# Ten context buffers in the first attention, and the ternary weights prepared in the second layer's scores stage

## The reference, cut to what the change touches

Four layers, each an attention and a feed-forward part, act on 64 sequences of 64 tokens of width 256. The change touches the first attention, the scores of the second layer's attention, and the third layer's ternary feed-forward part.

## Time and profile before

| what | us |
|---|---|
| measured, median of 3 | 2753.65 |
| the profiled execution's own time | 2742.11 |
| its span in the profile | 2739.9 |
| TensorE busy (matmul) | 2027.1 (74%) |
| VectorE busy | 1698.5 (62%) |
| GpSimd busy | 1171.9 (43%) |
| ScalarE busy | 955.9 (35%) |
| mean granted TensorE clock | 0.867 |

### The profile page before, as it was taken

How to read it: one execution, slowest core, us unless ns; L and a number is a source line. 1 busy time by engine, 2 the same in 40 slices (tenths; PEclk the granted TensorE clock), 3 DMA queues, 4 the chain that set the end, 5 groups by cost and what they waited for, 6 DMA issues and landing times. The chain is left out here.

```text
span 2739.9 us, 48536 instructions
## 1 busy us (share of the span) xinstructions
PE 2027.1 (74%) x16978; PEld 1516.2 (55%) x17010; DVE 1698.5 (62%) x3610; ACT 955.9 (35%) x2479; POOL 1171.9 (43%) x1481
## 2 busy tenths in 40 slices
PE   6776945644978167777777569859999999648995
PEld 5565835413856156666666346644656565336774
DVE  5543479415464978888888544547788887443335
ACT  3332211111433233334333222224666666422331
POOL 3331000354233745555555222335778787254331
PEclk8776975566989589999999789987999999869998
DMA  4225000353046200000000000014444443222336
GB/s 134 69 69 177 31 16 1 120 136 118 5 130 107 83 1 0 0 0 0 0 0 0 32 1 1 1 25 110 110 97 103 101 110 69 72 74 83 105 109 213
DMA packets 147087, 179.13 MB, mean 65 GB/s; under 512 B 30940, under 2 KB 128396, under 8 KB 142284
## 3 DMA queue, kind: packets, MB, share of 16 engines
q1 hardware_dynamic: 137084, 154.71, 21.3%
q0 software_dynamic: 9808, 21.93, 2.7%
HBM read 117.20 MB, written 58.79 MB: 64 GB/s over the span
## 5 line engine op out<-in xcount | busy, mean ns | idle before, releaser
L2525 DVE TENSOR_REDUCE mx<-bank 128x2 f32<-128x512 f32 x512 | 320.9, 679 | 98.6 <-PE bank L2387 98.4
L2491 ACT ACTIVATE e<-bank 128x512 f32<-128x512 f32 x512 | 269.7, 605 | 142.9 <-PE bank L2407 142.8
L2319 POOL TENSOR_TENSOR es<-e 128x256 f32<-128x256 f32 x384 | 271.4, 729 | 98.7 <-ACT e L2491 98.0
L2387 PE MATMUL bank<-k,q 72*128 72x256 bf16 x1024 | 205.1, 285 | 36.9 <-DMA k<-k_parts 36.7
L1680 POOL TENSOR_TENSOR q_l<-q_l,rot_l 64x1024 f32<-64x1024 f32 x64 | 150.7, 2355 | 182.1 <-DVE rot_l L1824 182.1
L2407 PE MATMUL bank<-q,k 74*128 74x256 bf16 x1024 | 197.2, 276 | 5.9 <-DMA q<-rows 3.5
L1721 PE MATMUL bank<-wvo,rd_l 128*128 128x256 f32 x512 | 120.7, 389 | 37.2 <-ACT rd_l L1779 37.2
L2387 PEld LDWEIGHTS bank<-k,q 72*128 72x128 bf16 x1024 | 92.7, 100 | 99.0 <-issue 51.0
L2424 PE MATMUL bank<-e,val 128*32 128x256 f32 x2048 | 142.9, 398 | 3.1 <-ACT nd L2486 0.7
L1699 PE MATMUL bank<-qcT,wq_abs 96*128 96x128 f32 x1024 | 125.2, 281 | 11.2 <-ACT qcT L1749 11.2
L2894 PE MATMUL bank<-w,hT 88*128 (+1 forms) x412 | 113.3, 399 | 24.6 <-ACT hT L2919 24.5
(11 more groups left out here) (452 smaller groups left out, 5272.5 us busy)
## 6 DMA issues: line engine op xcount, KB each, us to landing
q<-q_parts SPq DMA_DIRECT2D x32, 576.0 KB
k<-k_parts SPq DMA_DIRECT2D x96, 192.0 KB
got<-rows SPq DMA_DIRECT2D x71, 128.5 KB, 2.1
rows<-no_row SPq DMA_DIRECT2D x1, 9088.0 KB, 42.5
moe_rows<-zero_b SPq DMA_DIRECT2D x16, 512.0 KB, 5.8
w<-in_e0w SPq DMA_DIRECT2D x16, 512.0 KB, 3.9
moe_in<-moe_rows SPq DMA_DIRECT2D x16, 512.0 KB, 8.8
parts_y<-y SPq DMA_DIRECT2D x32, 256.0 KB, 4.6
```

The lines of the kernel that those rows point to most:

```text
L2319: nc.gpsimd.tensor_tensor(es[:, n, :], e[:, n, 0, :], e[:, n, 1, :], ALU.add).then_inc(s["sum_ready"], 1)
L2387: last = nc.tensor.matmul(scores(r)[:, qt * D:(qt + 1) * D], q[0:R, b, h * D + qt * P:h * D + qt * P + P], k[0:R, b, h * D:(h + 1) * D], s ...
L2491: nc.scalar.activation(e[:, slot(i, r), :, :].rearrange("p k n -> p (k n)"), scoresT(r)[:, :], ACT.Exp).then_inc(s["exp_ready"], 1)
L2525: v.tensor_reduce(mx[:, a.n, 0, at:at + 2], scores(r)[:, :].rearrange("p (a n) -> p a n", a=2), AX.X, ALU.max, negate=True).then_inc(s["ma ...
```

```diff
-        CTX, LEAD, KR, R, CH = 6, 3, 4, 3, 4
+        CTX, LEAD, KR, R, CH = 10, 3, 4, 3, 4
...
         wg = sb("wg_c", [P, DK, D]); xn = sb("xn_c", [P, WIDE, D]); xT = sb("xT_c", [P, WIDE, DK, P])
         zeros = sb("zeros_c", [P, P]); padded = sb("padded", [S, H1, 3 * S])
         s = open_sems(nc, ctx, "c_weights c_zero xn_ready feat_ready feat_copied gate_ready gate_copied used_ready "
-                      "sum_done c_chain padded_ready mixT_ready")
+                      "sum_done c_chain padded_ready mixT_ready q_loaded q_zero q_sums q_total q_chain")
+        raw12 = sb("raw12", [P, 2, DK * HID2]); raw3 = sb("raw3", [P, FT2, D]); ones = sb("ones_q", [P, P])
+        below = sb("below_q", [P, FT2 * D]); abs_sums = sb("abs_sums", [P, 3]); inv = sb("inv_q", [P, 3])
         block = ctx.enter_context(nc.Block())
+        magnitude = c.bank[4][:, 0:3]
         total = c.bank[7][0:S, 0:H1 * S]
+
+        MEASURED = 2
         def feat(j): return c.bank[j][:, 0:D]
         def gate(j): return c.bank[j][:, D:2 * D]
...
         @block.sync
         def _(sp):
             sp.dma_start(wg[:, :, :], c.d["wg"].rearrange("(k p) n -> p k n", p=P)).then_inc(s["c_weights"], 16)
+            for n, name in enumerate(("t1", "t2")):
+                sp.dma_start(raw12[:, n, :].rearrange("p (k n) -> p k n", k=DK),
+                             c.d[name].rearrange("(k p) n -> p k n", p=P)).then_inc(s["q_loaded"], 16)
+            full = HID2 // P
+            sp.dma_start(raw3[:, 0:full, :], c.d["t3"][0:full * P, :].rearrange("(k p) n -> p k n", p=P)).then_inc(s["q_loaded"], 16)
+            sp.wait_ge(s["q_zero"], 1)
+            sp.dma_start(raw3[0:HID2 - full * P, full, :], c.d["t3"][full * P:HID2, :]).then_inc(s["q_loaded"], 16)
+            sp.wait_ge(s["q_loaded"], 64)
         @block.gpsimd
         def _(pool):
             give_credit(pool, s, "xn_ready feat_ready feat_copied gate_ready gate_copied used_ready", WIDE // CREDIT)
             nc.gpsimd.memset(zeros[:, :], 0.0).then_inc(s["c_zero"], 1)
+            nc.gpsimd.memset(raw3[:, FT2 - 1, :], 0.0).then_inc(s["q_zero"], 1)
+            nc.gpsimd.memset(ones[:, :], 1.0).then_inc(s["q_zero"], 1)
             nc.gpsimd.memset(padded[:, :, :], 0.0).then_inc(s["c_zero"], 1)
         @block.tensor
...
                                                     c.gramT[:, h, bass.ds(t * P + 64 * b, S)],
                                                     start=False, stop=False, skip_group_check=True)
                     last.then_inc(s["used_ready"], 1)
+                if i == MEASURED + 1:
+                    pe.wait_ge(s["q_zero"], 2)
+                    pe.wait_ge(s["q_sums"], 3)
+                    nc.tensor.matmul(magnitude, ones[:, :], abs_sums[:, :], start=True, stop=True).then_inc(s["q_total"], 1)
             nc.tensor.matmul(total, zeros[:, 0:S], zeros[:, :], start=False, stop=True,
                              skip_group_check=True).then_inc(s["sum_done"], 1)
...
         @block.vector
         def _(dve):
+            v = nc.vector
+            qch = Chain(dve, s["q_chain"])
+
+            def magnitudes():
+                dve.wait_ge(s["q_loaded"], 64)
+                for n in range(2):
+                    v.tensor_reduce(abs_sums[:, n:n + 1], raw12[:, n, :], AX.X, ALU.add,
+                                    apply_absolute_value=True).then_inc(s["q_sums"], 1)
+                v.tensor_reduce(abs_sums[:, 2:3], raw3[:, :, :], AX.XY, ALU.add,
+                                apply_absolute_value=True).then_inc(s["q_sums"], 1)
+
+            def scales():
+                dve.wait_ge(s["q_total"], 1)
+                qch.link(v.tensor_scalar(inv[:, :], magnitude, 1.0 / (HID2 * D), EPS2, ALU.mult, ALU.add))
+                qch.link(v.reciprocal(inv[:, :], inv[:, :]))
+
+            def quantize(n):
+                src = raw12[:, n, :] if n < 2 else raw3[:, :, :].rearrange("p a b -> p (a b)")
+                dst = c.w12[:, n, :] if n < 2 else c.w3[:, :, :].rearrange("p a b -> p (a b)")
+                low = below[:, 0:DK * HID2 if n < 2 else FT2 * D]
+                qch.link(v.tensor_scalar(low, src, inv[:, n:n + 1], -0.5, ALU.mult, ALU.is_lt))
+                qch.link(v.tensor_scalar(src, src, inv[:, n:n + 1], 0.5, ALU.mult, ALU.is_gt))
+                qch.link(v.tensor_tensor(dst, src, low, ALU.subtract))
+
             for i in range(0, NT // WIDE):
                 for j, t in token_loop(i, WIDE):
                     dve.wait_ge(s["feat_ready"], freed(t))
                     normalize(nc, c, xn[:, j, :], t).then_inc(s["xn_ready"], 1)
+                if i == MEASURED:
+                    magnitudes()
+                if i == MEASURED + 2:
+                    scales()
+                if i >= MEASURED + 2 and i - MEASURED - 2 < 3:
+                    quantize(i - MEASURED - 2)
             ch = Chain(dve, s["c_chain"])
             dve.wait_ge(s["sum_done"], 1)
             mid = padded[:, :, S:2 * S]
...
 def stage_l2_ternary(nc, c):
...
-        w12 = sb("w12", [P, DK, 2, HW], BF16); w3 = sb("w3q", [P, FT2, D], BF16)
+        w12, w3 = c.w12, c.w3
...
-        with ExitStack() as pre:
-            wt = lambda n, sh: pre.enter_context(nc.sbuf_tensor(n, sh, F32))
-            raw12 = wt("raw12", [P, DK, 2, HW]); raw3 = wt("raw3", [P, FT2, D]); tmp = wt("tmp_q", [P, DK * 2 * HW])
...
-                            last = nc.tensor.matmul(dst, lhsT, w12[:, k, n, hidden], start=(k == 0 and part == 0),
+                            last = nc.tensor.matmul(dst, lhsT, w12[:, n, HID2 * k + hidden.start:HID2 * k + hidden.stop], start=(k == 0 and part == 0),
...
+    with ExitStack() as tern:
+        c.w12 = tern.enter_context(nc.sbuf_tensor("w12", [P, 2, DK * HID2], BF16))
+        c.w3 = tern.enter_context(nc.sbuf_tensor("w3q", [P, FT2, D], BF16))
+        first_layers(nc, c)
+        finish_stats(nc, c, "st5")
+        stage_l2_ternary(nc, c)
+    last_layer(nc, c)
```

More of the change, by code:

```diff
@@ L39 @@
 HID2, EPS2 = 704, 1e-8
+FT2 = -(-HID2 // P)
 H3 = 8
@@ L1273, in stage_l1_think @@
         row = {n: first.take(M, 1, D)[:, 0, :] for n in ("in_gamma", "in_beta", "agg_b", "pn_gamma", "pn_beta", "d2_b", "bc_b")}
+        last_x, n1, th = (first.take(M, 1, D)[:, 0, :] for _ in range(3))
+        nT = first.take(P, 1, DK * M)[:, 0, :]; hT = first.take(P, FT, M)
         then = Carve(c.raw)
@@ L1278, in stage_l1_think @@
         d1b = sb("d1_b", [P, FT])
-        last_x = sb("last_x", [M, D]); n1 = sb("n1", [M, D]); th = sb("thought", [M, D])
         bn = sb("bn_t", [M, 6]); mv = sb("mv_t", [M, 2]); ve = sb("ve_t", [M, 1]); rs = sb("rs_t", [M, 1])
-        nT = sb("nT", [P, DK * M]); hT = sb("hT_t", [P, FT, M])
         no_row = sb("no_row", [P, D]); no_home = sb("no_home", [P, T3])
@@ L1867, in _ @@
             back(NT - 1, 1)
-FT2 = -(-HID2 // P)
 def stage_l2_ternary(nc, c):
@@ L1882, in stage_l2_ternary @@
         hrest = sb("hrest_t", [P, LANES, HW]); hlow = sb("hlow_t", [P, LANES, HW], BF16)
-        s = open_sems(nc, ctx, "q_loaded q_zero q_sums q_total q_chain pad_set xn_ready feat_ready feat_copied rest_ready "
+        s = open_sems(nc, ctx, "pad_set xn_ready feat_ready feat_copied rest_ready "
                       "low_ready up_ready sig_ready h_ready turned_ready hT_ready hrest_ready hlow_ready down_ready "
                       "x_done add_chain")
-        with ExitStack() as pre:
-            wt = lambda n, sh: pre.enter_context(nc.sbuf_tensor(n, sh, F32))
-            raw12 = wt("raw12", [P, DK, 2, HW]); raw3 = wt("raw3", [P, FT2, D]); tmp = wt("tmp_q", [P, DK * 2 * HW])
[L1889 to L1935, removed]
@@ L2997, in layers, with first_layers @@
 def layers(nc, c):
+    with ExitStack() as tern:
[5 more added lines that the diff above has]
+    last_layer(nc, c)
+def first_layers(nc, c):
     with ExitStack() as keys:
@@ L3036, in layers, with last_layer @@
             stage_l2_attention(nc, c)
-    finish_stats(nc, c, "st5")
-    stage_l2_ternary(nc, c)
+def last_layer(nc, c):
     recycle(nc)
```

## The result

The changed kernel takes 2683.36 us (median of four runs, 2677.46 to 2686.35) against 2753.81 us before; the ratio is 0.9732, with a 95% interval of 0.9695 to 0.9769. The profiled execution took 2682.21 us with a span of 2680.3 us, at a mean granted clock of 0.88 (0.867 before).

What follows compares the result with a forecast made beforehand. The prediction took TensorE's waits for context loads in the first attention and the ternary weight block, alone on the path, as bounds: 2753.65 - 48 - 27 + 2 = about 2680 us, range 2655 to 2710.

Steps and rivals of the forecast that it cites:

- The total and the side: Whole kernel: 2680 us, 2655 to 2710; faster by over 0.2% at 0.96, within 0.2% at 0.02, slower at 0.02.
- The first attention: First attention: ten context buffers release the load four tiles earlier, TensorE's wait for the context vanishes, 48 us saved.
- a little for the clock: First attention: a small unsized gain from a higher granted clock, added to the 43 us of removed waits.
- the chain over the softmax: First attention: the path from readout over softmax to the next readout gives back part of the gain, no size given.
- The forecast's reason for the clock: First attention: without gaps on TensorE the granted clock rises from 0.71 towards the 0.94 of the scores stage.
- The distance from load to use: First attention: tile t+6's load waits for tile t's readout, too near its use; TensorE waits 1.7 us a tile.
- The key stores: First attention: GpSimd's 99.0 us of waiting stays harmless, as nothing on TensorE needs those tiles within three steps.
- The ternary stage: Third layer's ternary part: the weight block between statistics and first normalization leaves the path, about 27 us saved.
- The scores stage: Scores stage: about 17 us of moved VectorE work fits its idle time; 2 us charged for later start and extra matmul.

## Why the prediction held in its total, and which of its terms did not

**The main cause.** The kernel got 70 us faster through two things. With ten context buffers alone the first attention, counted from its first readout, fell from 196.1 to 149.5 us and the kernel by 29 to 49 us; in the changed kernel 36.7 us of that stage's gain are shorter matmuls at a higher granted clock (0.90 in place of 0.73), and 10.0 us are idle time of TensorE. With the ternary weights moved alone, 28 us went from the start of the ternary stage and the kernel fell by 13 to 29 us (2750.63 to 2726.88 us). The two ratios multiply to 0.9785 (0.9859 x 0.9925), against a measured 0.9732 for both. The difference is about 15 us and the intervals overlap, so the runs show no effect of one part on the other, but one of that size is not excluded.

**The total and the side.** The forecast was 2680 us with a range of 2655 to 2710; measured were 2683.36 us. Each part took away a wait of TensorE for something that could have come earlier, and the direction followed from that. That the size came out so close for the first attention, 48 us forecast and 46.7 measured, was luck.

**The first attention: right sum, wrong make-up.** This is the step that failed. For more buffers the forecast took 48 us as "the 43 us and a little for the clock, less what the chain from readout over softmax to the next readout gives back". All of the wait for the context did go, 42.9 us. But the chain over the softmax, to which the forecast gave no size, gave back nearly 30 of them: TensorE's wait for the transposed probabilities rose from 7.0 to 36.6 us. All idle time of TensorE in the stage together fell by 10.0 us only, from 57.84 to 47.85. The clock was not "a little" but the larger term: the same 809 matmul records took 101.55 us in place of 138.26, which is 36.7 of the 46.7 us. The two wrong sizes cancelled. That the clock is a cause and not a companion was shown by putting matmuls that compute nothing needed before the same late load: the kernel, with 130 matmuls more and six buffers still, took 2728.45 us against 2750.63, and its first attention 174.0 us in place of 196.1, at a granted clock of 0.89 in place of 0.73. At the lower of the two levels, 1.2 GHz, the four projections of a round took 1.22 us, at 2.4 GHz 0.61, where no wait stood before them.

The forecast's reason for the clock did not come true either. It expected the clock to rise because TensorE would be without gaps, as in the scores stage. From 80 to 130 us TensorE was busy 36.93 of 50 us after the change and 38.11 before, so it stood idle as much as ever, and yet the clock was 1.00 in place of 0.71. The single waits there differ: for the context they reached 2.5 us, for the softmax at most 1.4 us. No run varied the length of the waits by itself, so it stays open which property of them decides.

The Trainium skill says, in "TensorE: Matmul & The Clock Gate", section "HAM oscillation — how this bites in real kernels", that a loop which waits for a DMA in each pass can have its clock throttled in the wait, so that every pass starts cold. The trace agrees in part. From 80 to 130 us the granted clock was 0.71 with a wait for a load in every round and 1.00 with that wait gone. But not every pass started slow. In the kernel before, right after 14 of the 25 waits, the four projections took 0.71 us; one of these lies in the stretch from 111.5 to 115.5 us, where the clock was 1.00. Only after 3 waits did they take 1.22 or 1.23 us; two of these lie in the stretch from 117.5 to 129.9 us, where it was 0.51.

**The distance from load to use: right.** The forecast said that the load of a context tile was released by a readout too shortly before its use. The load went out right after the readout and was used 2.6 us later. Seven buffers in place of six, one step more, gave a first attention of 148.6 us, as good as ten.

**The key stores: right.** GpSimd's 99.0 us of waiting for the stores of the split keys were called harmless. After the change it still waits 44.7 us for them in 21 times, and no wait of TensorE in that stage is put down to GpSimd.

**The ternary stage: right.** About 27 us were forecast for taking the block that prepares the weights off the path. The time from the statistics to the first normalization went from 28.4 to 0.6 us, and the stage from 272.4 to 244.8 us; with the move alone it took 244.9.

**The scores stage: the cost was put too high.** The forecast charged 2 us for a later start and the extra matmul when the weights are prepared there. The window is 69.5 us against 69.3, with 15.6 us more work on VectorE (30.34 less 14.70). That work took the place of time in which VectorE had waited for TensorE before a normalization, 42.6 us before and 20.6 us after.

**What stays open.** By the two traces the thinking stage grew by 5.0 us, the third layer's attention shrank by 9.4 and its expert stage grew by 18.3. No run ties these to the change. In the traces of the five other kernels (the changed one, and those with ten buffers alone, seven buffers, the weights moved alone, and added matmuls) the expert stage took 401 to 407 us, also where only matmuls were added to the first attention (405.3), and only in the profiled execution of the kernel before 388.6; that execution took 2742.11 us, below the median of 2750.63. The thinking stage took 169.9 to 175.8 us without following either part: 175.8 with ten buffers alone and 170.6 with seven, in both of which its tensors lie as before. The third layer's attention took 514.7 to 525.5 us over the six traces, and 525.5 with ten buffers alone. There is one trace of the kernel before, so that its 388.6 us were a fortunate execution is argued and not shown.

## What to carry to other kernels

Where TensorE waits for a load in every round, compare the time between what releases the buffer and the first use of the new data with the time that the load takes. If it falls short by less than one round, try one buffer more before a deeper ring: here one was enough. Read the granted clock of the stretch beside the wait, and price a removed gap by the stage's matmuls at both levels, since the shorter matmuls may be worth more than the gap, and look for the wait that will take its place. Work on weights that depends on no activation belongs in an earlier stage in which its engine waits for another one; here it cost nothing there that could be seen.

## What the runs showed of the hardware

- A kernel with more matmuls was faster: 130 fillers of about 0.26 us each (1.28 us for five) raised the granted clock of the first attention from 0.73 to 0.89 and took 22 us off it.
- TensorE was busy almost equally long from 80 to 130 us before and after the change, 38.11 us at a clock of 0.71 and 36.93 us at 1.00, yet it ran 224 matmul records in the first and 320 in the second. The busy share alone would have shown no gain.
- The expert stage of the third layer varied by 18 us between executions in whose kernels it was the same code.
